# Deeper rings for the masked and plain tiles of a graph attention stage, a shorter round end, and first loads issued earlier

## The diff under test

Three groups of edits, all for `phase_attention`:

1. `RING` goes from 5 to 13 and `ARING` from 3 to 4. The room comes from three weight tiles (`wl_t`, `wr_t`, `wg_t`), which are released after the last phase that uses them (`drop_turned`). The splitting loop gets 4 `part` buffers instead of 2, and the low part for number i is taken after `weigh(i + 3)`.
2. The end of `finish`: ACT reads `fin` and takes exp without a min before it; DVE then adds min(exp, 1) to x and max(fin, 0) to x. The -1 is subtracted from the whole of x once, by POOL at the start of the phase (`pool.tensor_scalar` on 128x5120). So `finish` has 14 steps, and the bias step is no longer waited for by DVE.
3. SP issues the four quarters of counts for round 0 in the first block, once PE has made its last matmul on `x_feat` (`xl_mm` at NB), and the el rows of rounds 0 and 1 behind the write of the el rows.

```diff
-    RING, ARING = 5, 3
+    RING, ARING, PARTS = 13, 4, 4
...
+                sp.wait_ge(xl_mm, NB)
+                for i in range(4):
+                    counts(sp, 0, i)
                 sp.wait_ge(el_out, NB)
                 sp.dma_start(m.el_row[:, :], el_row).then_inc(el_kept, 16)
                 sp.wait_ge(el_kept, 16)
+                for it in range(2):
+                    lines(sp, it)
...
+                pool.tensor_scalar(m.x[:, :, :], m.x[:, :, :], 1.0, None, ALU.subtract)
                 for i in range(1, 2 * H, 2):
...
+                    if i >= PARTS and i % 2 == 0:
+                        dve.wait_ge(own_sem, lows[(i - PARTS) // 2])
+                    elif i >= PARTS:
+                        dve.wait_ge(low_done, (i - PARTS) // 2 + 1)
...
                 for i in range(2 * H):
                     weigh(i)
-                    if i % 2:
-                        k = i - 1
...
+                    if i % 2 and i >= 3:
+                        low(i - 3)
+                low(2 * H - 2)
...
-                    own.join(dve.tensor_tensor(flat, flat, bias[:, :].unsqueeze(1).to_broadcast([P, TB * GRP, DO]), ALU.add))
-                    yield
-                    dve.tensor_scalar(nflat, flat, 0.0, None, ALU.min).then_inc(min_done, 1)
-                    yield
-                    dve.wait_ge(exp_done, it + 1)
-                    own.join(dve.scalar_tensor_tensor(flat, flat, 0.0, nflat, ALU.max, ALU.add))
+                    flat = fin[:, :, :, :].rearrange("p q h d -> p (q h) d")
+                    dve.tensor_tensor(flat, flat, bias[:, :].unsqueeze(1).to_broadcast([P, TB * GRP, DO]),
+                                      ALU.add).then_inc(fin_done, 1)
                     yield
...
-                    own.join(dve.scalar_tensor_tensor(xv, fin[:, :, :, :].rearrange("p q h d -> p q (h d)"), -1.0, xv,
-                                                      ALU.add, ALU.add))
+                    dve.wait_ge(exp_done, it + 1)
+                    own.join(dve.scalar_tensor_tensor(xv, by_row(neg), 1.0, xv, ALU.min, ALU.add))
+                    yield
+                    own.join(dve.scalar_tensor_tensor(xv, by_row(fin), 0.0, xv, ALU.max, ALU.add))
...
-                    act.wait_ge(min_done, it + 1)
-                    act.activation(neg[:, :, :, :], neg[:, :, :, :], ACT.Exp).then_inc(exp_done, 1)
+                    act.wait_ge(fin_done, it + 1)
+                    act.activation(neg[:, :, :, :], fin[:, :, :, :], ACT.Exp).then_inc(exp_done, 1)
```

More of the change, by code:

```diff
@@ L1983, in phase_attention @@
     weighted, high_done, low_done = sem("att_weighted"), sem("att_high"), sem("att_low")
-    masked, used, plain_a, used_plain, evicted, acc_read, min_done, exp_done, tail = (
-        sem(f"att_{n}") for n in ("masked", "mask_used", "plain_a", "plain_used", "evicted", "acc_read", "min",
+    masked, used, plain_a, used_plain, evicted, acc_read, fin_done, exp_done, tail = (
+        sem(f"att_{n}") for n in ("masked", "mask_used", "plain_a", "plain_used", "evicted", "acc_read", "fin",
                                   "exp", "tail"))
@@ L2016, in phase_attention, with lines, counts @@
         pick = acc[:, at:at + NP].rearrange("p (t n) -> p t n", t=NT)
+        part += [acc[:, at + i * NT * DA:at + (i + 1) * NT * DA].rearrange("p (t d) -> p t d", t=NT) for i in range(2)]
         sums = acc[:, 0:2 * TB * (GRP + 1) * PW].rearrange("p (i q u w) -> p i q u w", i=2, q=TB, u=GRP + 1)
+        def lines(sp, it):
+            g, c = it // NB, it % NB
+            sp.dma_start(EL[:, it % 2, :, :],
+                         m.el_row[g * GRP:(g + 1) * GRP, c * BLK:(c + 1) * BLK].partition_broadcast(P)
+                         ).then_inc(el_in[it % 2], 16)
+        def counts(sp, it, i):
+            c = it % NB
+            sp.dma_start(A[:, i * QN:(i + 1) * QN, :],
+                         m.A_high[i * QN:(i + 1) * QN, :, c * BLK:(c + 1) * BLK].rearrange("t p n -> p t n")
+                         ).then_inc(a_in[i], 16)
         with nc.Block() as block:
@@ L2089, in _ @@
                     h, k = i // 2, i % 2
-                    act.activation(X[h // GRP][:, :, h % GRP, 2 * k * DA:(2 * k + 1) * DA], part[k],
+                    act.activation(X[h // GRP][:, :, h % GRP, 2 * k * DA:(2 * k + 1) * DA], part[i % PARTS],
                                    ACT.Copy).then_inc(high_done, 1)
@@ L2157, in _ @@
             def _(sp):
[L2158 to L2168, removed]
-                    for i in range(4):
[L2170 to L2176, removed]
+                for it in range(1, IT):
+                    for i in range(4):
+                        seen = (i + 1) * QN
+                        sp.wait_ge(masked, (it - 1) * GRP * NT + (GRP - 1) * NT + seen)
+                        sp.wait_ge(plain_a, (it - 1) * NT + seen)
+                        counts(sp, it, i)
                     if it + 1 < IT:
-                        lines(it + 1)
+                        sp.wait_ge(masked, it * GRP * NT)
+                        lines(sp, it + 1)
             @block.vector
@@ L2350, in program @@
         m.w1_rows, m.w2_rows = sb("w1_rows", [P, 2, DK], I32), sb("w2_rows", [P, 2, FH // P], I32)
-        m.wl, m.wr, m.wg = (sb(n, [P, DK, D]) for n in ("wl_t", "wr_t", "wg_t"))
         def token_tiles(name):
@@ L2421, in program @@
         for phase in phases[:upto]:
+            if phase is drop_turned:
+                phase()
+                continue
             with nc.cleanup_on_exit():
```

32 lines of the change are left out of this document (16 added, 16 removed).

## The program it belongs to

```
xl = norm(x) @ W                                  # 2500 x 64
el = xl @ Wl.T ; er = xl @ Wr.T                   # per node and head
e(edge) = leaky_relu(el[i] + er[j], 0.2)          # per edge and head
out[i] = sum_j count[i,j] exp(e) xl[j] / sum_j count[i,j] exp(e) + b
x = x + elu(out)
```

## The kernel as it stood

| | us |
|---|---|
| median of 3 runs (lowest to highest) | 3053.35 (3052.78 to 3055.44) |
| the profiled execution, its own time | 3075.53 |
| its span, first to last instruction | 3073.9 |
| PE busy | 2233.9 (73%) |
| DVE busy | 1752.6 (57%) |
| ACT busy | 1109.5 (36%) |
| POOL busy | 569.4 (19%) |
| mean granted TensorE clock | 0.838 |

### Profiler output for the unedited kernel

The page is one execution under the profiler, slowest core; times in us unless marked ns, Lnnn a source line. Parts: engine busy times, 40 slices in busy tenths (PEclk is TensorE's granted clock), DMA queues, the critical chain, the costliest instruction groups (busy, mean ns, idle before and its releaser), DMA issues. The chain is left out here.

```text
span 3073.9 us, 43892 instructions
## 1 busy us (share of the span) xinstructions
PE 2233.9 (73%) x12743; PEld 1686.6 (55%) x12744; DVE 1752.6 (57%) x4284; ACT 1109.5 (36%) x2048; POOL 569.4 (19%) x897
## 2 busy tenths in 40 slices
PE   5877886694683924774779359975588888569998
PEld 1233444353571513664349258863477777458887
DVE  7998885315346064445224745534777787545554
ACT  0244774101431002553124125631323323147765
POOL 2332331000302021563100126640100000000000
PEclk6798887796896966887899669986799999679999
DMA  1112343310001202443310125531212221000001
GB/s 42 52 69 119 154 171 130 118 69 5 23 4 70 104 4 90 138 135 112 137 62 1 40 90 156 157 100 49 89 55 70 83 67 50 11 12 21 21 21 34
DMA packets 134696, 225.35 MB, mean 73 GB/s; under 512 B 18141, under 2 KB 101342, under 8 KB 134420
## 3 DMA queue, kind: packets, MB, share of 16 engines
q1 hardware_dynamic: 121159, 187.11, 17.9%
q0 software_dynamic: 13392, 36.33, 4.1%
HBM read 146.00 MB, written 77.39 MB: 73 GB/s over the span
## 5 line engine op out<-in xcount | busy, mean ns | idle before, releaser
L2193 DVE SCALAR_TENSOR_TENSOR att_masked<-dinv_row,att_thr,x_feat 128x512 fp32r<-128x512 f32 x400 | 278.0, 747 | 109.8 <-PE att_ps L2305 94.7
L318 PE MATMUL count_ps<-hot_key,hot_lo 128*128 128x320 f16 x960 | 282.9, 356 | 50.0 <-DVE hot_key L300 28.9
L2305 PE MATMUL att_ps<-att_xl_parts,att_masked 128*128 128x260 f32 x1600 | 267.9, 314 | 58.4 <-DVE att_masked L2193 55.6
L1914 DVE TENSOR_TENSOR e_h_low<-x_feat,e_h_high 128x512 fp32r<-128x512 f32 (+1 forms) x240 | 169.5, 709 | 244.9 <-ACT e_h_high L1839 244.9
L299 DVE TENSOR_SCALAR hot_lo<-o_tok,key_stage 128x128 f16<-128x128 f16 x960 | 260.4, 271 | 48.2 <-POOL key_stage L281 45.0
L300 DVE TENSOR_SCALAR hot_key<-o_tok,key_stage 128x320 f16<-128x320 f16 x960 | 284.9, 297 | 0.2 <-issue 0.2
L797 PE MATMUL g_ps<-g_at,g_y 128*128 128x512 f16 x1170 | 261.7, 386 | 29.5 <-DMA g_at<-counts_t_high 23.9
L2305 PEld LDWEIGHTS att_ps<-att_xl_parts,att_masked 128*128 128x128 f32 x1600 | 223.9, 202 | 101.3 <-DVE att_masked L2193 75.4
L1838 ACT ACTIVATE x_feat<-e_hps,e_b 128x512 f32<-128x512 f32 (+1 forms) x240 | 177.6, 740 | 202.0 <-issue 99.5
L318 PEld LDWEIGHTS count_ps<-hot_key,hot_lo 128*128 128x128 f16 x960 | 97.6, 102 | 223.6 <-DVE hot_key L300 205.8
L797 PEld LDWEIGHTS g_ps<-g_at,g_y 128*128 128x128 f16 x1170 | 115.6, 99 | 173.2 <-DMA g_at<-counts_t_high 24.9
(11 more groups left out here) (469 smaller groups left out, 5103.5 us busy)
## 6 DMA issues: line engine op xcount, KB each, us to landing
g_at<-counts_t_high SPq DMA_DIRECT2D x12, 2560.0 KB
x_feat<-counts_high SPq DMA_DIRECT2D x40, 640.0 KB, 4.1
e_w_in<-in_L_ffn_W SPq DMA_DIRECT2D x34, 512.0 KB
counts_t_high<-turn_high SPq DMA_DIRECT2D x20, 640.0 KB, 3.0
counts_t_low<-turn_low SPq DMA_DIRECT2D x20, 640.0 KB, 4.2
counts_high<-row_high SPq DMA_DIRECT2D x20, 640.0 KB, 3.0
counts_low<-row_low SPq DMA_DIRECT2D x20, 640.0 KB, 4.1
e_w_in<-in_L_ffn_expert_w SPq DMA_DIRECT2D x45, 256.0 KB
```

Source lines behind the costliest of these rows:

```text
L318: pe.matmul(acc[:, q % 4, 0:KW], hot_lo[:, j, :], hot_key[:, j, :], start=False, stop=False, skip_group_check=True).then_inc(slot_free, 1)
L1914: dve.tensor_tensor(h_parts[i][1][:, v % 2, f, 0:w], h_sb[i][:, f, 0:w], h_parts[i][0][:, v % 2, f, 0:w].bitcast(F32), ALU.subtract).then_ ...
L2193: dve.scalar_tensor_tensor(S[:, n % RING, :], EL[:, it % 2, u - 1, :], thr[:, t, h:h + 1], A[:, t, :], ALU.is_gt, ALU.mult).then_inc(maske ...
L2305: mm = pe.matmul(ps[:, n % 2 * TB + q, 0:PW], side[:, q * P:(q + 1) * P], moving, start=(t == 0), stop=(t == NT - 1))
```

## Forecast, written ahead of the run

DVE and PE wait for each other in turn, which a deeper buffer mends. 65.8 + 5.8 + 4.0 + 0.5 + 6.5 - 2 = 80.6 us, so the median goes from 3053.3 to 2972.7, range 2962 to 2996.

## On the chip

Change in run time: -2.8%.

| | before | after |
|---|---|---|
| median of the runs, us | 3053.07 (4 runs, 3046.68 to 3055.44) | 2966.93 (4 runs, 2964.71 to 2970.09) |
| the profiled execution, us | 3075.53 | 2970.09 |
| the attention phase in it, us | 546.1 | 463.2 |

The ratio of the medians is 0.9722, with a 95% interval from 0.9704 to 0.974: 2.8% faster, 86 us. The attention phase is taken from the issue of its first load on SP (2109.84 before, 2086.56 after) to that of the next phase's first load behind it (2655.97 and 2549.77). It is 82.9 us shorter. The forecast was 80.6, and 2972.7 for the median.

A forecast was written before the change was run, and what follows sets the result against it.

The forecast's parts named there:

- standstills of rounds 1 to 9 and of round 0: DVE's stops at the full mask ring during PE's plain matmuls: 65.8 us saved in nine rounds, 5.8 in round 0.
- shorter end, nine rounds: End of `finish` on DVE: no min step and no wait for the bias step, 0.45 us each, 4.0 us saved.
- shorter end, behind the last round: After the last round the min step of 0.42 us stands alone on the path: 0.5 us saved.
- first loads: Start of round 0: counts and el rows loaded early, so DVE, ACT and PE start at once, 6.5 us saved.
- preparation: Splitting loop with four `part` buffers: 27.3 us against 27.5, so 0 gained, with 1.5 either way.
- clock: TensorE's low clock falling into plain groups: 2 us lost over all rounds, between 0 and 15.
- The round: One attention round: DVE resumes at D + 12.2 (D is mask 0's start), standstill 2.1 us, rounds of 36.8 us.
- Catching up: After DVE resumes, PE uses up 13 waiting masks, catching up about 11 us later near mask 22; then DVE bounds.
- the prediction's fourth delay of DVE: Splitting loop: all four POOL operations likely to meet a DVE operation, the last during the closing low parts; 10 us in all.
- The subtraction: POOL's subtraction from x at the phase's start: 13.9 us, costing nothing while DVE idles until 2138.46, 14 us to spare.
- slow plain groups: Stretches at 1.2 GHz lengthen PE's plain matmuls: 2 us taken off; as a rival 15 us, so 2986, chance 0.11.
- the slower one, PE at 1.2 GHz throughout: Rival: PE needs 53 us a round against 44.5, 89 us slower in all, so 3142; chance 0.03.

The follow-up runs named there:

- e4: The changed kernel with the old five closing steps of `finish` and ACT's exp behind the min step, no POOL subtraction: median 2971.3 us, ratio to before 0.9742.
- e1: The changed kernel with the mask ring back at 5 buffers instead of 13: median 3035.0 us, ratio to the kernel before 0.9946.
- e2: The changed kernel with a mask ring of 9 buffers instead of 13: median 3004.8 us, ratio to the kernel before 0.9849.
- e7: The kernel before with only the mask ring raised to 13 and the three weight tiles released for room: median 2984.4 us, ratio 0.9785.
- e8: The changed kernel with one step of `finish` after each mask from 5 to 12, then after every second: median 2946.7 us, ratio to before 0.9663.
- e5: The changed kernel with the first loads of counts and el rows issued behind the preparation block again: median 2976.8 us, ratio to before 0.9763.
- e10: The changed kernel with two more passes over x on POOL behind the subtraction, each waited for: 2982.0 us (one run).
- e11: The changed kernel with POOL's subtraction from x behind its four low parts instead of ahead of them: 2980.9 us (one run).
- e12: The changed kernel with two `part` buffers and the old order of the splitting loop: 2971.5 us (one run).
- e9: The e8 kernel with all eight low parts of the preparation made by DVE, none by POOL: median 2946.7 us, ratio to the kernel before 0.9655.

## Review

### Why the prediction was right

The forecast of the median, 2972.7, was 5.8 us too high. Of the 86.1 us gained in the medians, 80.6 were forecast; 2.3 of the rest lie in the phase, and the other 3.2 outside of what was changed (the 0.3 that is left is the fourth run of the kernel before). The sum, with what the profiles show in its place:

| term | predicted | measured |
|---|---|---|
| standstills of rounds 1 to 9 and of round 0 | 65.8 + 5.8 = 71.6 | 94.7 - 22.9 = 71.8 |
| shorter end, nine rounds | 4.0 | 9 x ((44.53 - 9.35) - (36.74 - 1.98)) = 3.8 |
| shorter end, behind the last round | 0.5 | 10.42 - 9.97 = 0.45 |
| first loads | 6.5 | 6.5 (6.92 to 0.44 behind POOL's last operation) |
| preparation | 0 | 0.4 |
| clock | -2 | -1, within the first line |
| sum | 80.6 | 82.9 (the lines above: 83.0) |

(The 10.42 and 9.97 us go from ACT's last eviction to the last step, 2625.99 to 2636.41 before and 2519.59 to 2529.56 after.) e4, which undoes both lines of the shorter end, lost 4.7 us. That the lines add up so well is in part luck. From the first mask to the last eviction the phase lost 76.2 us, 0.6 more than the lines for it, 0.5 of them because the last eight matmuls of the kernel before took 1.90 us instead of 1.40. And from the last step to the next phase's first load it is 0.65 longer than before (19.56 to 20.21).

**The round.** Every point of it holds: resumption at D + 12.2 (12.16), standstill 2.1 (1.98), rounds of 36.8 (36.74). Round 0's standstill, 4.3 forecast, was 4.04 here and 4.1 to 4.8 in the seven other kernels with the same round 0. The same arithmetic gave e1, e2 and e7 within 1 us of standstill, before they ran. It works because the standstill has one cause, the plain group, whose length hardly changed with what DVE did.

**Catching up.** I had PE catch up near mask 22, and it does. The first gap between its matmuls is behind mask 25, but its weight loads, which need the masked tile, wait for DVE before that:

```profile
2283.64 1.20 PEld L2311 LDWEIGHTS att_ps<-att_xl_parts,att_masked 128*128 128x128 f32 x8 [0.17 <-DVE att_masked L2200]
```

That is the first such wait of the round, 10.71 us behind the first masked matmul, where 22 masks at 4 x 0.12 are 10.6. From there on the matmuls are further apart: the 104 take 13.66 us, which at 0.12 each would be 12.6.

**The end of a round:**

```profile
2290.84 0.69 DVE L2236 TENSOR_TENSOR att_fin<-att_fin,att_bias 128x512 f32<-128x512 f32 x1
2291.44 1.41 DVE L2200 SCALAR_TENSOR_TENSOR att_masked<-dinv_row,att_thr,x_feat 128x512 fp32r<-128x512 f32 x2
```

From the bias step to the next mask it is 0.60 us where it was 0.72, as expected; the min step is gone.

**The splitting loop.** The total was right, the way to it was not:

```profile
2128.46 1.51 DVE L2158 SCALAR_TENSOR_TENSOR att_acc<-att_acc,att_w_g 128x1300 f32<-128x1300 f32 x1 [0.55 <-ACT att_w_f L2105]
...
2132.82 7.95 POOL L2058 TENSOR_TENSOR att_xl_parts<-att_acc,att_xl_parts 128x1300 fp32r<-128x1300 f32 x2 [32.83 <-ACT att_xl_parts L2109]
2134.16 4.04 DVE L2164 TENSOR_TENSOR att_xl_parts<-att_acc,att_xl_parts 128x1300 fp32r<-128x1300 f32 x1
2138.23 3.91 DVE L2158 SCALAR_TENSOR_TENSOR att_acc<-att_acc,att_w_g 128x1300 f32<-128x1300 f32 x1
...
2145.02 4.03 DVE L2158 SCALAR_TENSOR_TENSOR att_acc<-att_acc,att_w_g 128x1300 f32<-128x1300 f32 x1
...
2150.39 2.92 DVE L2164 TENSOR_TENSOR att_xl_parts<-att_acc,att_xl_parts 128x1300 fp32r<-128x1300 f32 x2
2151.88 4.00 POOL L2058 TENSOR_TENSOR att_xl_parts<-att_acc,att_xl_parts 128x1300 fp32r<-128x1300 f32 x1 [4.20 <-ACT att_xl_parts L2109]
```

Three DVE operations are stretched from 1.5 to 4.0, as before. But three of POOL's are stretched as well, from 2.71 to 4.0 each: the first, since DVE's fourth weighing had begun 0.08 us earlier; the second, since DVE's low part got its turn ahead of it (7.95 for the two); and the last, since DVE's last low part had begun. So the prediction's fourth delay of DVE did not come; DVE's two closing low parts take 2.92 together. The loop ends 2.6 us behind them, with POOL's last, which is about what that delay would have been: 12 x 1.44 + 3 x 2.5 + 2.6 = 27.4. That the total was right is luck in this term.

**The subtraction** cost nothing, and stayed ahead of 2138, which is 2115 in this profile:

```profile
2086.81 13.18 POOL L2053 TENSOR_SCALAR x_tok<-x_tok 128x5120 f32<-128x5120 f32 x1
2086.86 14.07 DVE L2119 TENSOR_TENSOR att_acc<-att_spare_no,spare_col 128x2560 f32<-128x2560 f32 x1 [3.14 <-POOL att_spare_no L2051]
...
2115.12 0.22 DVE L2125 COPY att_el<-att_ps 128x80 f32<-128x80 f32 x1 [14.12 <-issue]
```

13.18 us for the expected 13.9. It holds DVE's first operation for 14.07 instead of 2.83, and both end 14 us before DVE is wanted.

**The clock.** I took 2 us off for slow plain groups; it was 1.0. Of the eight windows from one plain group to the next, in rounds 1 to 8, seven are 36.73 to 36.88 us long and read 1.00. In the kernel before, the same windows read 1.00 once, 0.96 four times and 0.92 three times, among them that of the earlier trace rows. The one that is left is that of round 1 (window, us, busy time and matmuls, granted clock, DMA share, GB/s), shown with the round behind it and with the place in it where the clock fell:

```profile
2187.69:2225.29 37.60, 34.46 (x242) 0.96 0.29 86
2225.29:2262.17 36.88, 33.73 (x242) 1.00 0.27 85
2221.00:2223.00 2.00, 1.35 (x8) 0.79 0.93 263
2223.00:2225.00 2.00, 2.00 (x11) 0.50 0.24 66
2225.00:2227.00 2.00, 2.00 (x16) 0.85 0.84 259
```

For some 3 us around the end of round 1 PE has the lower of its two clocks, 1.2 GHz. Before that it had been waiting for DVE again and again, 0.5 to 0.65 us behind every eighth matmul. The last 16 masked matmuls take 3.63 us instead of 2.73, so PE comes 0.9 late to the plain group of round 2, and DVE stands 2.98 there instead of 1.98. The same kernel with the ring of 5 (e1), in two windows:

```profile
2274.00:2318.00 44.00, 36.91 (x242) 0.96 0.23 73
2318.00:2362.00 44.00, 37.31 (x245) 0.96 0.24 74
```

So the clock falls more often where PE waits for DVE more often. PE's waits for DVE in the ten rounds are 94 in the kernel before and in e1, 66 in e2, 42 in the changed kernel and 18 in e8; of the eight windows, 7, 6, 6, 1 and 1 read below 1.00. Which round it falls in, no row tells: the same waits stand in rounds 2 to 8 without it. Among kernels with rounds like these, e5 and e10 have no such round, e11 has one, e12 two. The 1.0 us is thus the luck of one execution, between 0 and 2. The Trainium skill (TensorE: Matmul & The Clock Gate, "Part 1: The HAM clock gate") has it that activity releases the throttle; the rows agree with it, and the sum without the 2 us would have been the better one, 82.6. No rival came true; for the slower one, PE at 1.2 GHz throughout, a whole round would have to read near 0.50, and the lowest, round 0, reads 0.94.

### What to carry to other kernels

When two engines wait for each other in turn, the depth of the buffer between them is worth the producer's step times the added slots, and the side work that lies between these steps, until it covers the stretch in which the consumer is elsewhere. The number follows from one round of the timeline. Side work of the producer belongs into that stretch: with eight steps there instead of two, the last 2.0 us of standstill left each round at no memory. By deeper rings that would take about two more buffers, as an estimate (2 masks of 0.664 and the step of 0.73 between them are 2.06); no run tried it. In these runs a long operation on POOL was free only as long as DVE had nothing with two SBUF inputs to do, however small.

### What the runs showed of the hardware

A DVE instruction with two inputs in SBUF stood still beside a running POOL instruction that reads SBUF: 10.04 us for a 128x4 subtraction (e10), while the copy out of PSUM right ahead of it, 0.22 us, ran through. It did not wait for the very end: it was over at 2127.41, and the pass beside it at 2129.12 (2102.05 + 27.07), 1.7 us later. Beside the 2.71 us low parts DVE got its turn as they ended, even with POOL's next one ready: in the changed kernel the second of POOL's two from 2132.82 had no wait ahead of it, and DVE's low part of 2134.16 ended at 2138.20, before it. Whichever came first held the other up: like operations cost DVE 2.5 us three times and POOL 1.3 us three times. The Trainium skill (SBUF — State Buffer, "Who interferes with whom") says the same of the shared read interface, and the trace agrees. Taking the work away from POOL altogether made the loop 4.1 us shorter (e9): POOL's four low parts save DVE 4 x 1.44 = 5.8 us, but DVE waits three times 2.5, and the loop ends only with POOL's last, 2.6 us behind DVE.
